# Macaron block on eight cores: first FFN tile ahead of the second turn, loads and the last tile reordered

## The edit

In the prologue TensorE runs the first tile's FFN ahead of the second turn, "r" of it as soon as ws is there, and the order of later turns changes. The statistics of tile 3 move on VectorE behind the first tile's two additions; ScalarE normalises tile 2 ahead of its first copy of tile 1, and the copy of the first "L" turn goes from ScalarE to VectorE. The loads' order on GpSimd's queue becomes wqk 0, cst up to C_PRE, wqk 1, wv 0, wqk 2, wqk 3, wv 1, with the columns from C_PRE on behind the last piece of wo. The last tile is computed as one piece of 512 columns and two of 256, each complete with its share of wr, and is added and stored in these three parts.

```diff
--- before.py
+++ after.py
@@ -82,6 +82,9 @@
             _ad += 1
             EMPTIED["w", _d[1], 0] = EMPTIED[_d] = ("a", _ad)
             ADDED["w", _d[1]] = _ad
+    elif _d[:2] == ("f2", NT - 1):
+
+        pass
     elif _d[2] == "r":
         if BANK[_d] == 3:
             _ad += 1
@@ -124,8 +127,8 @@
-PRO = [("T", 0), ("T", 1), ("F", 0), ("S", 0), ("T", 2), ("F", 1), ("S", 1), ("T", 3), ("F", 2),
-       ("S", 2), ("L", 0), ("F", 3), ("L", 1), ("S", 3), ("q", 0), ("k", 0), ("q", 1), ("L", 2),
+PRO = [("T", 0), ("F", 0), ("S", 0), ("T", 1), ("T", 2), ("F", 1), ("S", 1), ("T", 3), ("F", 2),
+       ("S", 2), ("L", 0), ("F", 3), ("S", 3), ("L", 1), ("q", 0), ("k", 0), ("L", 2), ("q", 1),
        ("L", 3), ("k", 1)]
 TURNS = [d for d in PRO if d[0] in "TL"]
 TURN_AT = {d: k for k, d in enumerate(TURNS)}
@@ -322,6 +325,7 @@
         s_y = [sem(f"s_y{t}") for t in range(NT)]
         s_wl = [sem(f"s_wl{i}") for i in range(6)]
         s_wo, s_cst, s_bias, s_g = sem("s_wo"), sem("s_cst"), sem("s_bias"), sem("s_g")
+        s_cpre = sem("s_cpre")
         a_step, d_step, g_step = Steps(sem("a_step")), Steps(sem("d_step")), Steps(sem("g_step"))
@@ -370,7 +374,28 @@
                     mm = te.matmul(bank(d), lhs[:, at + i, :], w[:, i, :], start=i == 0, stop=i == 3)
                 mm.then_inc(s_piece, 1)
+            def last_tile(kind, t):
+
+                wait_turned(kind, t)
+                lhs = lnf[:, RING_AT[kind, t] % RING]
+                for what, (w, at), c0, c1 in (("r", (ws, 4), 0, 512), ("i", (wd, 0), 0, 256),
+                                              ("s", (wd, 0), 256, 512)):
+                    d = (kind, t, what)
+                    empty_bank(d)
+                    for i in range(4):
+                        te.matmul(bank(d)[:, 0:c1 - c0], lhs[:, at + i, :], w[:, i, c0:c1],
+                                  start=i == 0, stop=False)
+                    if what == "r":
+                        te.wait_ge(s_xp, XP_AT[kind, t])
+                    for i in range(4):
+                        mm = te.matmul(bank(d)[:, 0:c1 - c0], lhs[:, 8 + i, :], wr[:, i, c0:c1],
+                                       start=False, stop=i == 3)
+                    mm.then_inc(s_piece, 1)
+
             def ffn_tile(kind, t):
+                if (kind, t) == ("f2", NT - 1):
+                    last_tile(kind, t)
+                    return
                 wait_turned(kind, t)
                 ffn_piece(kind, t, "r")
                 ffn_piece(kind, t, "i")
@@ -469,6 +494,7 @@
             def prefix_sums(b):
                 te.wait_ge(s_chv, b + 1)
+                te.wait_ge(s_cpre, 16)
                 te.matmul(PVt[:, 256:512], pre[:, b * 128:b * 128 + 128], chv[:],
                           start=True, stop=True, skip_group_check=True).then_inc(s_pre, 1)
@@ -534,16 +560,20 @@
             for what, t in PRO:
                 if what in "qk":
-                    te.wait_ge(s_la, 2)
+                    te.wait_ge(s_le, 1)
+                    te.wait_ge(s_la, 1)
                     qk_half(what, t, 0)
                     continue
                 if what == "F":
                     te.wait_ge(s_te, t + 1)
                     if t == 0:
-                        te.wait_ge(s_wd, 4)
+                        te.wait_ge(s_wd, 3)
                         te.wait_ge(s_wr, 4)
                     ffn_piece("f1", t, "r")
+                    if t == 0:
+
+                        te.wait_ge(s_wd, 4)
                     ffn_piece("f1", t, "i")
                     continue
                 if what == "S":
@@ -574,7 +604,7 @@
             for b in range(NB):
                 if b == 0:
-                    te.wait_ge(s_le, 2)
+                    te.wait_ge(s_le, 3)
                     te.wait_ge(s_cst, 16)
                 else:
                     for t in range(4 * b, 4 * b + 4):
@@ -694,16 +724,15 @@
             sc.wait_ge(s_wd, 2)
             sc.mul(w_to(wr, 0), w_from(0), 0.5).then_inc(s_wr, 1)
             turned(0)
+            normalise("n1", 2)
             turned(1)
-            normalise("n1", 2)
             normalise("n1", 3)
             turned(2)
             normalise("n2", 0)
             turned(3)
             normalise("n2", 1)
-            turned_ln2(0)
+            normalise("n2", 2)
             turned_ln2(1)
-            normalise("n2", 2)
             scale_of("n2", 3).then_inc(s_rv, 1)
             for b in range(NB):
@@ -787,7 +816,7 @@
                 for which, t in LATE[b]:
                     normalise(which, t)
             sc.wait_ge(s_last, 2)
-            sc.dma_start(out=y_out[1920:2048, 512:1024], in_=xs(15)[:, 512:1024]).then_inc(s_y[15], 16)
+            sc.dma_start(out=y_out[1920:2048, 512:768], in_=xs(15)[:, 512:768]).then_inc(s_y[15], 16)
         @block.vector
         def _(v):
@@ -846,11 +875,15 @@
                     v.scalar_tensor_tensor(x2, both, 1.0, x2, MULT, ADD,
                                            accum_out=msum[:, 16 + t:17 + t]).then_inc(s_add, 1)
                     mean_of("n2", t)
-                elif t < NT - 1:
+                else:
                     v.tensor_tensor(x2, both, x2, ADD).then_inc(s_add, 1)
-                else:
-                    for h in range(2):
-                        v.tensor_tensor(x2[:, h], bank(d), x2[:, h], ADD).then_inc(s_last, 1)
+
+            def add_last(kind, t):
+                v.wait_ge(s_b3, t + 1)
+                for what, c0, c1 in (("r", 0, 512), ("i", 512, 768), ("s", 768, 1024)):
+                    v.wait_ge(s_piece, PIECE_AT[kind, t, what] + 1)
+                    v.tensor_tensor(xs(t)[:, c0:c1], bank((kind, t, what))[:, 0:c1 - c0],
+                                    xs(t)[:, c0:c1], ADD).then_inc(s_last, 1)
             def add_out(t):
                 v.wait_ge(s_piece, PIECE_AT["w", t, 1] + 1)
@@ -892,10 +925,13 @@
                 v.scalar_tensor_tensor(w_to(wd, eh), w_from(eh), -0.5, wi_at(eh),
                                        MULT, ADD).then_inc(s_wd, 1)
             stats_in(2)
-            stats_in(3)
             for t in range(NS):
+                if t == 3:
+                    turned(0)
                 add_parts("f1", t)
                 add_both("f1", t)
+                if t == 0:
+                    stats_in(3)
             m = slice(16 + 3, 16 + 4)
             v.wait_ge(s_rv, 1)
@@ -995,6 +1031,9 @@
                         stats_in(OUT_ST[b][t])
                     add_out(t)
                 for kind, t in FFN_D[b]:
+                    if (kind, t) == ("f2", NT - 1):
+                        add_last(kind, t)
+                        continue
                     add_parts(kind, t)
                     add_both(kind, t)
@@ -1003,6 +1042,11 @@
             def load_qk(i):
                 o = i * 256
                 g.dma_start(out=wqk[:, :, :, o:o + 256], in_=w_qk[i]).then_inc(s_wl[i], 16)
+
+            def load_cst(c0, c1):
+
+                g.dma_start(out=cst[:, c0:c1], in_=cst_in[:, c0:c1]).then_inc(
+                    s_cst if c0 == 0 else s_cpre, 16)
             def load_v(i):
                 o = i * 512
@@ -1052,25 +1096,26 @@
             g.wait_ge(s_g, 16)
             expand(g, 4, 4).then_inc(s_gy, 1)
             load_qk(0)
+            load_cst(0, C_PRE)
             shift_scale("n1", 0)
             g.wait_ge(s_bias, 16)
             g.tensor_scalar(bias_sb[:], bias_sb[:], 0.5, 1.0, MULT, MULT).then_inc(s_half, 1)
             shift_scale("n1", 1)
-            g.dma_start(out=cst[:], in_=cst_in).then_inc(s_cst, 16)
             g.wait_ge(s_half, 1)
             add_bias("n1", 0)
-            load_v(0)
+            load_qk(1)
             shift_scale("n1", 2)
-            load_qk(1)
             add_bias("n1", 1)
             add_bias("n1", 2)
             shift_scale("n2", 0)
             add_bias("n1", 3)
             shift_scale("n2", 1)
+            load_v(0)
+            shift_scale("n2", 2)
             load_qk(2)
-            shift_scale("n2", 2)
+            load_qk(3)
             load_v(1)
-            load_qk(3)
+
             def load_x(t):
                 g.dma_start(out=xs(t), in_=x_in[t * 128:t * 128 + 128, :]).then_inc(s_xl[t], 16)
@@ -1085,6 +1130,8 @@
                     if b == 0 and 1 <= f < 5:
                         load_wo(f - 1)
+                    if b == 0 and f == 4:
+                        load_cst(C_PRE, C_END)
                     if b == 0 and f == 7:
                         load_x(8)
                     if b == 1 and f in (2, 4):
@@ -1208,8 +1255,11 @@
                 store(t)
             sync.wait_ge(s_last, 1)
             sync.dma_start(out=y_out[1920:2048, 0:512], in_=xs(15)[:, 0:512]).then_inc(s_y[15], 16)
+            sync.wait_ge(s_last, 3)
+            sync.dma_start(out=y_out[1920:2048, 768:1024],
+                           in_=xs(15)[:, 768:1024]).then_inc(s_y[15], 16)
             for t in range(NT):
-                sync.wait_ge(s_y[t], 16 if t < NT - 1 else 32)
```

(1 more changed line is left out.)

## The computation

```python
x = x + 0.5 * ffn(layernorm(x))     # complex linear layer
x = x + attn(layernorm(x))
x = x + 0.5 * ffn(layernorm(x))

def ffn(x):                          # W_real, W_imag: 512 x 512, each from two small factors
    x_real, x_imag = split(x, 2)
    return concat([x_real @ W_real.T - x_imag @ W_imag.T + bias_real,
                   x_real @ W_imag.T + x_imag @ W_real.T + bias_imag])

def attn(x):                         # 16 heads of 64, 32 chunks of 64 tokens
    q, k, v = split(x @ W_qkv)
    local = softmax(causal(q @ k.T * SCALE)) @ v            # inside each chunk
    cross = sigmoid(q . cum_k * SCALE)                       # sums of the chunk means of k
    out = local + 0.5 * cross * cum_v                        # and of v, of the chunks before
    return out @ W_out
```

## Where the time went without the edit

| | |
|---|---|
| median of 3 runs | 368.04 us (367.5 to 370.93) |
| the profiled execution's own time | 366.9 us |
| its span, slowest core | 365.4 us (all cores 364.5 to 365.4) |
| TensorE busy | 341.3 us, 93% |
| VectorE busy | 246.3 us, 67% |
| GpSimd busy | 204.2 us, 56% |
| ScalarE busy | 190.0 us, 52% |
| chain of waits | TensorE 77%, DMA 10%, VectorE 5%, issue 3%, GpSimd 3% |

### Its profile

The page is one execution under the profiler, slowest core; times in us unless marked ns, Lnnn a source line. Parts: engine busy times, 40 slices in busy tenths (PEclk is TensorE's granted clock), DMA queues, the critical chain, the costliest instruction groups (busy, mean ns, idle before and its releaser), DMA issues.

```text
span 365.4 us, 8506 instructions; the slowest of 8 cores (364.5 to 365.4 us)
## 1 busy us (share of the span) xinstructions
PE 341.3 (93%) x2749; PEld 163.4 (45%) x2792; DVE 246.3 (67%) x437; ACT 190.0 (52%) x371; POOL 204.2 (56%) x158
## 2 busy tenths in 40 slices
PE   4597899899999999999999999999999999999995
PEld 3454644344443444444444444445444444445442
DVE  3986587478777664578759675488456564685886
ACT  1885355445671476748700456758802667544450
POOL 3796169828188269766362065954480565930293
PEclk9999999999999999999999999999999999999999
DMA  6999999999444034432494022225344131324147
GB/s 175 285 200 162 147 145 167 171 148 222 150 79 96 2 73 109 111 58 59 118 225 150 0 45 57 60 44 90 60 114 172 31 57 32 74 44 174 31 80 294
DMA packets 79371, 41.23 MB, mean 113 GB/s; under 512 B 60384, under 2 KB 74976, under 8 KB 79328
## 3 DMA queue, kind: packets, MB, share of 16 engines
q1 hardware_dynamic: 63680, 28.72, 35.2%
q0 software_dynamic: 15504, 11.70, 21.9%
q10 hardware_dynamic: 144, 0.26, 0.2%
HBM read 26.16 MB, written 8.39 MB: 95 GB/s over the span
## 4 chain that ended last, share of the span: by engine, by line
PE 77%; DMA 10%; DVE 5%; issue 3%; POOL 3%; ACT 1%; DVEq 0%; SPq 0%; POOLq 0%; ACTq 0%
PE D L370 20%; PE D L392 15%; PE D L422 13%; PE D L411 13%; PE D L403 12%; DMA wqk<-w_qk 8%; POOL x_sb L1029 2%; DMA x_sb<-x_in 2%; DVE x_sb L832 1%; POOL stage L1024 1%; PE SS L443 1%; PE PVt L443 1%; DVE x_sb L850 1%; DVE ws L890 1%; PE PVt L465 1%
## 5 line engine op out<-in xcount | busy, mean ns | idle before, releaser
L1029 POOL TENSOR_TENSOR x_sb<-x_sb,bias_sb 128x1024 f32<-128x1024 f32 x32 | 75.2, 2352 | 21.1 <-ACT stage L672 17.6
L1024 POOL TENSOR_SCALAR stage<-x_sb,negm,rstd 128x1024 bf16<-128x1024 f32 x40 | 47.6, 1192 | 55.3 <-ACT rstd L651 55.1
L1044 POOL TENSOR_TENSOR P<-P,smr 128x512 bf16<-128x512 bf16 x32 | 33.3, 1042 | 67.7 <-DVE smr L921 67.7
L422 PE MATMUL D<-wv,ln2t 128*128 128x512 bf16 x251 | 59.4, 379 | 0.4 <-issue 0.2
L403 PE MATMUL D<-ln2t,wqk 128*128 128x512 bf16 x230 | 55.7, 379 | 1.9 <-DMA wqk<-w_qk 1.1
L411 PE MATMUL D<-ln2t,wqk 128*128 128x512 bf16 x232 | 55.2, 380 | 1.3 <-issue 1.3
L392 PE MATMUL D<-wo,qT 128*128 128x512 bf16 x248 | 54.8, 379 | 1.5 <-issue 0.7
L736 ACT CAST qT<-D 128x512 bf16<-128x512 f32 x32 | 18.5, 577 | 54.7 <-PE D L403 50.0
L392 PEld LDWEIGHTS D<-wo,qT 128*128 128x128 bf16 x256 | 24.8, 98 | 30.0 <-issue 0.5
L422 PEld LDWEIGHTS D<-wv,ln2t 128*128 128x128 bf16 x256 | 24.7, 98 | 29.4
L743 ACT CAST kT<-D 128x512 bf16<-128x512 f32 x32 | 18.7, 585 | 35.7 <-PE D L411 34.5
(11 more groups left out here) (121 smaller groups left out, 467.6 us busy)
## 6 DMA issues: line engine op xcount, KB each, us to landing
y_out<-x_sb SPq DMA_DIRECT2D x15, 512.0 KB, 3.1
x_sb<-x_in SPq DMA_DIRECT2D x10, 512.0 KB, 10.6
wqk<-w_qk POOLq DMA_DIRECT2D x4, 1024.0 KB, 23.1
x_sb<-x_in POOLq DMA_DIRECT2D x6, 512.0 KB, 5.9
wv<-w_v POOLq DMA_DIRECT2D x2, 1024.0 KB, 20.9
wo<-w_out POOLq DMA_DIRECT2D x4, 512.0 KB, 21.4
bias_sb<-bias_in SPq DMA_DIRECT2D x1, 512.0 KB, 9.0
PT<-P SPq DMA_TRANSPOSE x32, 2.5
```

Of the source, the lines that this page charges most:

```text
L422: mm = te.matmul(bank(d), ln2t[:, i, i4 * 128:i4 * 128 + 128], wv[:, i, half * 512:half * 512 + 512], start=i == 0, stop=i == 7)
L1024: g.tensor_scalar(stage[:, k % 3, :], xs(t), negm[:, m:m + 1], rstd[:, m:m + 1], ADD, MULT).then_inc(s_n[which], 1)
L1029: g.tensor_tensor(xs(t), xs(t), bias_sb[:], ADD).then_inc(s_b1 if which == "n1" else s_b3, 1)
L1044: g.tensor_tensor(p3, p3, smr[:, u % 2].unsqueeze(2).broadcast_to((128, 8, 64)), MULT).then_inc(s_pn, 1)
```

## Forecast, written ahead of the run

TensorE, busy 93% of the span, was taken as the bound. Minus 0.6 (middle of first block), plus 2.3 (prefix matrix), minus 0.5 (end) gave about plus 1.2 on 368.04 us: 369.2 us, range 366.2 to 372.2.

## On the chip

The kernel now needs 2.5% more time.

The changed kernel takes 378.1 us (median of four, 376.65 to 385.34) against 367.81 us (before, now four runs): a ratio of 1.0247 (95% interval 1.0164 to 1.0329). The ratio compares mean times and leaves out the run of 385.34 us, which fell in a slower state of the chip. The profiled execution took 376.65 us.

The account below looks back on a forecast made before the run.

Parts of the forecast that it names:

- The weights keep their total but change order.: Middle of the first block: last q and k weights come ahead of v's second half, so TensorE's 1.1 us wait goes.
- The wait for the prefix matrix: First block's prefix sums: matrix lands about 1 us after the last output weights; TensorE waits some 3 us, central 2.3 us.
- The start: Before the first projections: they start perhaps 0.5 us later, behind the fourth tile's delayed normalisation and ScalarE's following work.
- The idle time that the first FFN tile was to use: At the start: the first FFN tile, ahead of the second turn, uses about 1 us of idle TensorE.
- the fourth tile's statistics: VectorE at the start: some 2.9 us later behind the first additions; the tile's turn moves from 23.39 to about 24.5 us.
- The end: Last tile: about 0.9 us more TensorE matmuls, but less VectorE work behind the last one; about 0.5 us won.

## Review

### Why the prediction was wrong

The forecast was 369.2 us, a change within 1% (0.3% slower); measured were 378.1 us, 2.5% slower. The main cause is the new order of the weight loads: the first half of the v weights is issued some 19 us later (35.8 us against 16.3), and the last q and k piece goes ahead of v's second half. With v's first half alone moved back the changed kernel was level with before (1.0005, 0.9973 to 1.0037). With the last two loads alone put back, the wait for the transposed P was gone on every core and 1.0105 (0.9987 to 1.0223) remained. Put alone into the kernel before, the late first half (issued at 28.7 us there) did nothing (0.9991, 0.9955 to 1.0027); both moves together gave 1.0121 (1.0008 to 1.0234) and up to 4.9 us of waiting for P.

- **"The weights keep their total but change order."** This is the step that failed. It asked only when each weight is needed, and there it was right: the 1.1 us wait for the last q and k piece went. It did not ask what else the DMA engines carry at that time. On the slowest core that half landed at 71.8 us instead of 57.5, so it went beside the transposes and not mostly ahead of them, and the weights ended at 89.8 us against 86.0. The transposes still open then met the loads of the next x tiles, in packets of 4,096 bytes; the last one took 14.18 us to land (7.3 to 9.5 us for the last four before).
- **A term that was missing.** TensorE waited 3.4 us for that P and ran at 1.2 GHz from about 104 us to 110.6 us. Between the prefix sums and the output projection the slowest core lost 3.7 us. With the x loads held until P was transposed, this wait was gone and the ratio was 1.0107 (1.0068 to 1.0146).
- **The wait for the prefix matrix.** Forecast 2.3 us, the low end of what its own figures gave (2.2 to 4.7 us); measured 2.4 us on the slowest core, up to that on four cores, none on the other four. The mechanism held, and on the slowest core the size, but it is not the main cost: with the matrix loaded at the start the kernel still took 1.0192 (1.0095 to 1.0289), and with the matrix left late and v's first half early no core waited for it.
- **The start.** Forecast 0.5 us later; measured 4.5 us on core 0 and 3.1 us on core 1 (first whole q piece, 43.2 to 47.7 and 42.8 to 45.9 us). Two terms were off. The idle time that the first FFN tile was to use was not won: on core 0 it began at 16.30 us, 16.21 before, and ran at a granted clock of 0.50 (1.91 us for four matmuls, 1.03 before, when the clock was 1.00). And the fourth tile's statistics, behind the additions that this tile feeds, came 5.7 us later and not 2.9, so the tile's turn came at 27.96 us and not at 24.5. Yet with v's first half early the start was as late (48.0 us) and the time was that of before. With the statistics alone moved ahead, q came 1.0 to 2.3 us earlier and the kernel stayed 3.1% slower. So this misjudged term did not decide the outcome.
- **The end.** Forecast 0.5 us won; measured 1.2 and 1.3 us (core 0 and core 1, from the last output matmul to the end).
- **One core for eight.** The sum was made on one core's rows, and before all cores agreed within 0.9 us. After the change half the cores were nearly level with before and the time is that of the worst: +10.1 us on core 0, +0.4 us on core 1.

How much of v's second half went beside the transposes can be counted in the traces: of its 1,024 packets, those sent after the first packet of a transpose of P, core by core.

| kernel | packets of v's second half beside the transposes | cores that waited over 1 us for P |
|---|---|---|
| before | 72 to 231 | none |
| before, v's first half late | 209 to 457 | none |
| before, that and the last two loads swapped | 961 to 1,024 | three |
| the change | 840 to 870 on four cores, 1,024 on four | the latter four |
| the change, v's first half early | 386 to 634 | none |
| the change, last two loads put back | 0 to 89 | none |
| the change, start as before | 1,000 to 1,024 | all eight |
| the change, fourth tile's statistics ahead | 807 to 955 on four, 1,018 to 1,024 on four | the latter four |
| the change, matrix at the start | 835 to 907 on four, 1,022 to 1,024 on four | two of the latter |
| the change, x loads held | 853 to 905 on four, 1,024 on four | none |

No core waited on which fewer than 1,000 of them met the transposes. Of those with 1,000 or more some were spared, and all of them where the x loads were held.

What stays open: the two moves of loads alone explain, by the middle of a wide interval, about half of the 2.5%; how the rest divides between the late matrix and the later start was not separated. That the old start with the new loads was slowest of all (1.0338) fits a TensorE that comes earlier to loads that do not, but this was only argued. Why one core of a pair is late was not tried. The Trainium skill, "HBM Reference", section "Specifications (TRN2)", says that two cores share an HBM domain's bandwidth; no run here shows whether that parts them.

### What to carry to other kernels

When loads are reordered, list everything that the DMA engines carry in that stretch, transposes too, with the size of the packets, and ask which of it is last at its deadline; a load that was early enough for its own reader may still hold back another queue. Taking one wait away can let the bound engine run into a dearer one: with both moves of loads in the kernel before, the wait for the last q and k piece was gone; the five cores that waited at most 0.6 us for P ended at 362.3 to 365.9 us, the other three at 366.2 to 371.0. Read the profile of all cores before summing on one: where cores drift apart, the time is that of the last.

### What the runs showed of the hardware

And a lateness of a few microseconds in the loads was not smoothed out but grew: with the start as late in both, 89.8 against 85.2 us for the last weights became 105.8 against 99.9 us for the first output matmul on the same core, and 375.0 against 367.9 us at its end.
